# Later sums of the first token tiles, and an earlier inverse root and first slots, in an attention and expert-routing kernel

### Which function is being tuned?

```python
x = L0_attn_x                                   # (8, 512, 256) f32
x = x + attention(layernorm(x), ...)            # 16 heads of 16; only the first 16 rows of a batch attend,
                                                # up to 3 iterations; the other rows get the bias ob
t = layernorm(x)                                # 4096 tokens of 256
scores = sigmoid(t @ router_weight.T)           # 32 experts in 4 groups
# best 2 groups, then best 4 experts of a token; weights normalised and times 2.5
y_e = (silu(t @ gate_w[e].T) * (t @ up_w[e].T)) @ down_w[e].T      # inner size 128
mixed = sum over the token's 4 experts of weight * y_e
shared = (silu(t @ shared_gate_w.T) * (t @ shared_up_w.T)) @ shared_down_w.T   # inner size 256
return x + mixed + shared
```

### What was edited?

The sums of the first eight token tiles (four pairs, 0 to 3) begin four loop tiles later. Loads 5 to 12 of pair rows are issued 1 to 4 loop tiles later, and the first two stores 2 and 3 tiles later. On GpSimd the inverse root of the first group of tiles (1 to 4) stands ahead of six small constants. On VectorE the last two pieces of the first part of the choice of experts, which give its slots, stand ahead of the attention preparations P1 and P2.

```diff
-SUM_AT = [71, 75, 79, 83, 96, 100, 104, 108, 113, 118, 127, 131]
-LOAD_AT = {78: 0, 79: 1, 80: 2, 81: 3, 83: 4, 86: 5, 87: 6, 90: 7, 95: 8, 96: 9, 97: 10, 99: 11, 101: 12, 111: 13,
+SUM_AT = [75, 79, 83, 87, 96, 100, 104, 108, 113, 118, 127, 131]
+LOAD_AT = {78: 0, 79: 1, 80: 2, 81: 3, 83: 4, 89: 5, 91: 6, 94: 7, 96: 8, 98: 9, 99: 10, 102: 11, 104: 12, 111: 13,
            112: 14, 115: 15, 117: 16, 119: 17, 120: 18, 123: 19, 127: 20, 128: 21, 130: 22, 131: 23}
-STORE_AT = {93: 0, 98: 1, 116: 2, 124: 3}
+STORE_AT = {95: 0, 101: 1, 116: 2, 124: 3}
...
 FILL_DVE = [
-    "R0 R0 N6 R0 R0 R0 R0 P0 P1 P2 R0 R0 N0 U0 N1 N2 U1",
+    "R0 R0 N6 R0 R0 R0 R0 P0 R0 R0 P1 P2 N0 U0 N1 N2 U1",
...
             const(pool.tensor_copy(ident_b[:, :], ident[:, :]))
+            inverse_root(ROOTS[2])
             const(pool.tensor_copy(vals.rearrange("p g (j n) -> p (g j) n", j=4)[:, :, 4 * HD:],
...
             const(pool.affine_select(lower[:, :], ones_b[:, :], [[1, P]], ALU.is_gt, 0.0, base=0,
                                      channel_multiplier=-1))
-            inverse_root(ROOTS[2])
             const(pool.memset(e_row[:, :, :], 0.0))
```

### What did one profiled run look like?

The page is one execution under the profiler, slowest core; times in us unless marked ns, Lnnn a source line. Parts: engine busy times, 40 slices in busy tenths (PEclk is TensorE's granted clock), DMA queues, the critical chain, the costliest instruction groups (busy, mean ns, idle before and its releaser), DMA issues.

```text
span 437.4 us, 9564 instructions
## 1 busy us (share of the span) xinstructions
PE 366.9 (84%) x2370; PEld 298.3 (68%) x2370; DVE 305.7 (70%) x1103; ACT 238.2 (54%) x612; POOL 301.1 (69%) x438
## 2 busy tenths in 40 slices
PE   0468899999798898799949999999499999999920
PEld 0354666757336455688849899999399999999910
DVE  3769996964995965378624458886269569886984
ACT  1453693578464747557725566666156666656610
POOL 5511888787877888687887777778756666666630
PEclk9998998999989999999988999999889999999975
DMA  7990232522328958878855885562799988998855
GB/s 169 248 337 27 91 116 103 197 104 90 115 103 342 392 234 263 266 248 294 267 190 181 254 244 174 175 187 98 231 351 293 355 283 275 337 377 288 299 176 188
DMA packets 47322, 98.02 MB, mean 224 GB/s; under 512 B 8729, under 2 KB 31006, under 8 KB 46240
## 3 DMA queue, kind: packets, MB, share of 16 engines
q1 hardware_dynamic: 34256, 62.70, 45.9%
q0 software_dynamic: 12720, 34.62, 21.2%
q10 hardware_dynamic: 288, 0.03, 0.1%
HBM read 53.93 MB, written 44.57 MB: 225 GB/s over the span
## 4 chain that ended last, share of the span: by engine, by line
PE 46%; issue 15%; POOL 15%; DMA 10%; DVE 9%; ACT 4%; SPq 0%; POOLq 0%; DVEq 0%; ACTq 0%
POOL pairs_dram L797 12%; PE two_banks L1237 11%; PE two_banks L1061 9%; PE two_banks L1250 6%; PE two_banks L1112 5%; PE two_banks L1016 3%; DMA slots_dram<-loopb,slot_i 3%; PE two_banks L1224 3%; PE two_banks L1010 2%; DMA loopb<-slots_dram 2%; DMA pairs_dram<-routing,loopb 2%; DMA x_sb<-pairs_dram 1%; DMA loopb<-pairs_dram 1%; PE two_banks L1196 1%; DVE gu_w L1410 1%
## 5 line engine op out<-in xcount | busy, mean ns | idle before, releaser
L787 POOL DMA_INDIRECT slots_dram<-loopb,slot_i x128 | 128.7, 1006 | 49.3 <-issue 26.9
L1237 PE MATMUL two_banks<-routing,staged_w 128*128 128x128 f32 x1096 | 147.7, 279 | 0.2 <-ACT routing L953 0.2
L1237 PEld LDWEIGHTS two_banks<-routing,staged_w 128*128 128x128 f32 x1096 | 136.2, 195 | 0.6 <-ACT routing L953 0.4
L1250 PE MATMUL two_banks<-dn_w,routing 128*128 x274 | 84.5, 391 | 8.1 <-DVE routing L1848 7.9
L1848 DVE TENSOR_TENSOR routing<-routing,two_banks 128x128 f32<-128x128 f32 x137 | 38.8, 284 | 58.1 <-ACT routing L958 53.0
L1885 DVE COPY staged_w<-gu_w 128x512 f32 x137 | 64.5, 471 | 11.8 <-issue 8.4
L958 ACT ACTIVATE routing<-two_banks 128x128 f32<-128x128 f32 x137 | 38.0, 277 | 59.9 <-PE two_banks L1237 59.6
L1061 PE MATMUL two_banks<-gu_w,sgu_w 128*128 128x512 f32 (+1 forms) x128 | 64.5, 637 | 2.9 <-DVE loopb L1645 2.2
L1224 PE MATMUL two_banks<-ident,loopb 128*128 128x128 f32 x274 | 53.5, 278 | 7.3 <-DMA loopb<-slots_dram 7.3
L797 POOL DMA_INDIRECT pairs_dram<-routing,loopb x44 | 44.5, 1011 | 21.3 <-issue 21.0
L953 ACT ACTIVATE routing<-two_banks 128x256 f32<-128x256 f32 x137 | 51.9, 380 | 10.4 <-PE two_banks L1224 10.2
(11 more groups left out here) (302 smaller groups left out, 515.7 us busy)
## 6 DMA issues: line engine op xcount, KB each, us to landing
loopb<-slots_dram SPq DMA_DIRECT2D x137, 128.5 KB
routing<-pairs_dram SPq DMA_DIRECT2D x15, 512.0 KB, 7.1
loopb<-pairs_dram SPq DMA_DIRECT2D x10, 512.0 KB, 4.2
slots_dram<-blank SPq DMA_DIRECT2D x33, 136.0 KB, 26.8
gu_w<-in_gate_up SPq DMA_DIRECT2D x2, 2048.0 KB, 10.9
out<-x_sb SPq DMA_DIRECT2D x7, 512.0 KB, 6.8
x_sb<-pairs_dram SPq DMA_DIRECT2D x7, 512.0 KB, 5.1
gu_w<-in_gate_up SPq DMA_DIRECT2D x6, 512.0 KB
```

Of the source, the lines that this page charges most:

```text
L787: pool.indirect_dma_start(out=slots_dram, out_offset=bass.IndirectOffsetOnAxis(ap=slot_i[:, at:at + 1], axis=0), in_=xg[:, r, :] if n < TT ...
L1237: ins = pe.matmul(bank[2 + u % 2][:, m * P:(m + 1) * P], staged_w[:, u % 2, c, m * I:(m + 1) * I], xT[:, u % 2, c, :], start=(c == 0), sto ...
L1250: ins = pe.matmul(y_ps(u), hid[:, u % 2, 0:P], w, start=True, stop=True)
```

### What were the times without the change?

| what | us |
|---|---|
| median of 3 runs (lowest, highest) | 438.7 (438.0, 441.52) |
| profiled execution: its time, its span | 439.3, 437.4 |
| TensorE, GpSimd, VectorE, ScalarE busy | 366.9, 301.1, 305.7, 238.2 |
| first indirect move of GpSimd begins | 41.66 |
| the two attention preparations on VectorE (L1616, L1620), from and to | 38.04, 39.28 |
| first matmuls of two loop tiles in a row, in the steady loop | 306.91, 308.45 |
| TensorE busy, span from 243 to 309 | 65.75 of 66.00 |
| TensorE busy, span from 309 to 322 (granted clock 0.74) | 6.60 of 13.00 |
| TensorE busy, span from 322 to 417 | 94.93 of 95.00 |
| last scatter of GpSimd begins | 419.54 |

### Faster or slower?

The kernel now needs 1.1% less time.

| | before | after |
|---|---|---|
| median us (lowest, highest; 16 runs each) | 439.0 (436.87, 443.49) | 434.82 (431.78, 438.48) |
| ratio, 95% interval | | 0.9891 (0.9860 to 0.9923) |
| span of the profiled execution | 437.4 | 432.6 |

The change makes the kernel faster by 1.1%: 4.8 us by the ratio, 4.2 us between the medians. Ratios here are taken over the fast runs alone, so they can differ a little from the quotients of the medians, which are over all runs.

The account below looks back on a forecast made before the run. The prediction took TensorE to set the main loop's time, at 1.545 us a tile, until the wait for rows at loop tile 71. Its sum was 438.7 - 6.3 - 1.3, about 431.0 us, range 427.0 to 435.5 us.

Parts of the forecast that it names:

- faster by over 1%: Whole kernel: the outcome given a chance of 0.82, against 0.14 for within 1% and 0.04 for slower.
- one load: First sums, loop tile 71: rows issued after the scatters of the first 63 tiles landed, taking 5.26 us.
- The hole in TensorE's work: Main loop, 308.45 to 320.34 us: two tiles in 11.9 us where 3.1 us is normal, 8.8 us lost.
- About 1.5 us of waiting stays: Sums at tile 75: VectorE arrives at 313.5 us, the second load lands at 315.1 us.
- Another 1 us: Sums at 83 and 87: their loads wait for GpSimd's scatters of tiles 73 and 78, costing 1 us.
- The loop's sum: Main loop: the 8.8 us hole, less 1.5 us of remaining waiting and 1 us for later loads, gains 6.3 us.
- 1.3 us of it reaches the loop: Start: root 1.8 us and first slots 1.2 us earlier; TensorE's work and input DMAs take part, 1.3 us remains.
- The way to the other side: Sums 83, 87 and 96: GpSimd's backlog makes each load 5 us late, the clock falls again, 440 us.
- the predicted 7.6: Whole kernel: the gain in us from 6.3 us in the loop and 1.3 us from the start.

### Why was the prediction right, and where terms of its sum were wrong?

**The main cause.** Before, VectorE began the first sums at loop tile 71, while the rows were still on their way. TensorE idled 6.40 us for the product that VectorE makes behind them, and with the slow tiles after that the loop tiles 68 to 80 took 28.00 us where 18.5 are normal. The change starts the sums at tile 75: the rows are there, and the twelve tiles take 18.59 us. With the later sums, loads and stores alone (the schedule alone, below) the kernel took 436.98 us against 441.12, ratio 0.9926 (0.9890 to 0.9963), and its tiles 68 to 80 took 19.00 us; with the earlier root and slots of the first phase alone the idle time of TensorE stayed, at 6.36 us. The measured 434.82 us, a ratio of 0.9891 (0.9860 to 0.9923), lie inside the predicted 427.0 to 435.5 us, near its upper end and 3.8 us above the point of 431.0. The forecast "faster by over 1%" came true narrowly: the interval reaches below 1%.

**Which rows were late.** The prediction speaks of one load, issued behind the scatters of the first 63 tiles, that took 5.26 us. The trace of before has two. The first went out at 307.94 us, and VectorE waited 4.77 us for it; the second went out at 309.80 us, behind the scatter of one tile more (begun at 306.75 us, landed 2.46 us later), and it is this one that took 5.26 us. VectorE waited for both:

```profile
312.16 0.48 DVE L1859 SCALAR_TENSOR_TENSOR x_sb<-loopb,wts,x_sb 128x256 f32<-128x256 f32 x1 [4.77 <-DMA loopb<-pairs_dram]
315.09 0.48 DVE L1859 SCALAR_TENSOR_TENSOR x_sb<-loopb,wts,x_sb 128x256 f32<-128x256 f32 x1 [2.44 <-DMA loopb<-pairs_dram]
```

The mechanism and the 315.09 us that the sum rests on stand as predicted.

**The hole in TensorE's work, put at 8.8 us.** Right in mechanism; between tiles 68 and 80 it was 9.4 us.

**"About 1.5 us of waiting stays" at the first sums' new place, tile 75: wrong.** VectorE's first two sums there run from 314.60 us with no idle time in front. The step took 313.5 us for VectorE's arrival from the trace of before; the whole loop stood 1.1 us later in this execution, and the second rows were needed only near 315.0 us. In the other kernels with the later sums some waiting of VectorE did stay: 0.85 us with the schedule alone, 1.07 us with the sums of pairs 2 and 3 moved three tiles further, 0.23 us with the later sums on the old load times. TensorE idled at most 0.2 us for it there. So the term was too large even where VectorE waited.

**"Another 1 us" for the later loads, which stand behind GpSimd's scatters: the right mechanism, too small.** GpSimd, which had caught up in the hole, now lags: tile 78's scatter starts at 327.02 us, lands 4.60 us later, and the load behind it takes 5.27 us more. VectorE waits 2.64 us at tile 83 and 1.59 us at tile 87, and tiles 80 to 92 take 3.2 us more than before. The estimate named the two sums but gave the scatter no such time to land. The profile of before had it: 44 scatters of the loop took 4.8 us to land in the median, against 2.5 us for GpSimd's 128 indirect moves, most of them in the first phase. The Trainium skill, "DMA: Bandwidth & Descriptors", section "Anatomy of one DMA — SWDGE (gpsimd) path", says that most of such a DMA's fixed cost is the time until the last write is confirmed, and puts the fixed cost at about 2 us. The moves' 2.5 us are near that; the 4.60 us here are more than twice as much, and the measurement decides.

With the old load times under the later sums these waits went (tiles 80 to 92 in 18.60 us), which shows that they came from when the loads were issued. But the gain was lost again at tiles 92 to 100 (15.94 us against 13.00), where a 128.5 KB load of slots took 9.36 us behind 512 KB transfers. With the loads moved later, which the prediction priced only as a wait, TensorE had none of these waits for slots at those tiles. With the sums of pairs 2 and 3 three tiles later still, both costs were absent from the trace: tiles 68 to 136 took 106.40 us against 108.49. Whether that kernel is really faster stays open: ratio 0.9859 (0.9788 to 0.9930).

**The loop's sum came out by luck.** The errors (1.5 us of waiting at tile 75 too much, 2.2 us at the later sums too little, and a hole 0.6 us larger than taken) nearly cancel: the loop's gain from tile 68 to 136 was 6.3 us, the predicted 6.3 us, by a sum whose parts were wrong.

**"1.3 us of it reaches the loop" from the earlier root and slots: not shown.** The root came 1.36 us earlier and not 1.8, as it now waits for VectorE's variances, and GpSimd's first move 2.0 us. By the times something is gained: with these edits alone the ratio was 0.9954 (0.9913 to 0.9996), 2.0 us, with an interval from nearly nothing to 3.8 us. But the traces do not show how. GpSimd's 33rd move waits for the slots of the second group of tiles, which VectorE makes at 85.99 us in the whole change and at 85.98 us in the kernel with the schedule alone, whose first phase is that of before: the move starts at 86.45 and 86.44 us, and the lead is gone. The prediction had it run on through the moves. The loop's tile 0 then came at 182.18 us (whole change) and 181.85 us (schedule alone), against 181.78 us before and 181.07 us with the first-phase edits alone. Three kernels with the same edited first phase and later sums had it at 182.18, 181.88 and 179.68 us, so one trace of each cannot measure 1.3 us here.

In the profiled execution of the whole change the first loop tiles ran at a granted clock of 0.66 from 179 to 184 us (1.00 before), and tile 68 came 1.1 us late. The kernel with the schedule alone shows the same 0.66 and also comes to tile 68 late (302.73 against 302.18 us). So that loss isn't a cost of the first-phase edits. Whether it differs between executions or comes with the later sums is open: all four kernels that have them show the lower clock, the two others do not, in one trace each.

**The way to the other side,** the later loads each 5 us late and 440 us, did not come: the waits were 2.64 and 1.59 us, and TensorE's clock stayed at 1.00 from 300 to 343 us.

**The size.** The whole profile gained 4.8 us of span: 6.3 in the loop from tile 68, minus 1.1 at tile 68, minus 0.4 in the last part. The parts measured alone give 3.3 + 2.0 us by their ratios. The 2.8 us that are missing against the predicted 7.6 can't be put on one term by the times: the schedule alone gained 3.3 us where its trace has 4.0 from tile 68 to 136, less than the 6.3 of the whole change's trace, because its waits at tiles 84 and 88 were longer (80 to 92 in 23.78 us).

### What carries over to other kernels?

A consumer placed a fixed number of steps after its producer waits for the slowest link between them: here scatter, landing, load, landing. Find the wait that ends last, move the consumer past it, and then recompute every later deadline with the producer at its own pace, since an engine that caught up in the old wait will now lag. Before loads are moved earlier, look at what shares their queue: a small load behind several large ones may pay for all of them (9.36 us here, 3.4 us in the median).

### What did the runs show of the hardware?

- Indirect scatters land unevenly: 2.46 us for the one in front of the second row load of before, 4.60 us for tile 78's in the whole change, and 5.05 and 5.22 us for the last ones of before and of the whole change. The median of 44 scatters of the loop in the kernel before is 4.8 us, that of the 128 moves, most of them in the first phase, 2.5 us.
- Idle times of TensorE that differ by half a microsecond went with different clocks. At the start of the loop, after 1.24 us (before) and 0.69 us (first phase alone) of waiting for slots, the granted clock was 1.00, the level of 2.4 GHz, from 179 to 184 us, and the first tile's eight matmuls took 1.16 us. After 1.70 us (whole change) and 1.46 us (schedule alone) it was 0.66, a mean over both levels (0.50, the level of 1.2 GHz, from 180 to 182 us with the schedule alone), and they took 1.91 and 1.99 us. The other two kernels agree: 0.66 after 1.62 us (the later sums with the old load times) and after 1.74 us (the sums of pairs 2 and 3 later still, from 176.5 to 181.5 us). The idle time alone does not decide it: in the middle of the loop, waits of 1.73 us (whole change) and 1.89 us (schedule alone) left the clock at 1.00 from 300 to 343 us. TensorE's rows at the loop's first turn, of before and then of the whole change:

```profile
179.21 0.73 PE L1224 MATMUL two_banks<-ident,loopb 128*128 128x128 f32 x4 [1.24 <-DMA loopb<-slots_dram]
180.12 1.16 PE L1237 MATMUL two_banks<-routing,staged_w 128*128 128x128 f32 x8 [0.18 <-ACT routing L953]
```

```profile
179.02 0.99 PE L1224 MATMUL two_banks<-ident,loopb 128*128 128x128 f32 x4 [1.70 <-DMA loopb<-slots_dram]
179.93 1.91 PE L1237 MATMUL two_banks<-routing,staged_w 128*128 128x128 f32 x8
```

Some 0.5 us more of waiting thus went with about 1.5 us more for the first two tiles' matmuls (the second tile's took 1.77 us against 1.06). What was behind the two clock levels was not tried.
